# Layer 0 routed experts: the token permutation is inverted with one-hot products, and rows are gathered group by group inside the expert loop

### Which function is being tuned?

```python
shared = silu(xf @ sw1) @ sw2                        # 176 hidden units
scores = sigmoid(xf @ gate_w.T)                      # 16 experts in 4 groups
group_scores = top_k(scores.reshape(N, 4, 4), 2)[0].sum(-1)
masked = scores, zero outside the 2 best groups
tw, ti = top_k(masked, 2); tw = tw / (tw.sum(-1) + 1e-20)
out = shared + sum over the 2 chosen experts e of tw_e * (silu(xf @ w1[e]) @ w2[e])
```

### Which lines change?

The two blocks become one. Tokens are stored once, unsorted, to `tokens` in DRAM. After `idx`, DVE splits each row number into a tile and a place, makes one-hot matrices of both, and 32 accumulating TensorE products turn them into `source`, the token held by every row. GpSimd then gathers four tiles at a time from `tokens` by `source`, two groups ahead of the loop. The zeroed DRAM list, the scatter and the plain row loads go. The squares of the context move from ScalarE to GpSimd; the scans are done in place on DVE ahead of the routing; the shared expert's products stand around the routing, its results are copied out of PSUM by ScalarE, and DVE adds `x_res` to them after `source`. Routing steps up to `idx`, the code of the experts, and the loop's own arithmetic are as before. The table of constants becomes 129 columns wider, with the row written out for every partition.

```diff
-        zeros = sb("zeros", [P, D])
         decay = sb("decay", [P, KC])
         kv = sb("kv", [P, KC, NB * P])
-        code = sb("code", [P, MAX_TILES0 // GROUP], mybir.dt.int32)
-
-        rows_in = nc.dram_tensor("expert_rows", [MAX_TILES0 * P, D], F32).ap()
...
+        at = np.cumsum([0, NB * E0, NB, MAX_TILES0, GROUP, 1, P, 1])
+        carry, fills, tile_no, places, one, part_no, own_part = (table[:, a:b] for a, b in zip(at, at[1:]))
+
+        dead = kv[:].rearrange("p c t -> p (c t)")
+        ends = np.cumsum([0, 2 * NB * P // 2, 2 * NB * MAX_TILES0])
+        in_part = dead[:, ends[0]:ends[1]].bitcast(BF16).rearrange("p (b t) -> p b t", t=P)
+        ids = dead[:, ends[1]:ends[2]].bitcast(BF16).rearrange("p (b k t) -> p b k t", k=2, t=MAX_TILES0)
+        without_x = xt
+        in_tile = sb("in_tile", [P, 2 * NB, MAX_TILES0], BF16)
+
+        tokens = nc.dram_tensor("tokens", [NB * P, D], F32).ap()
...
+        S_BANKS, H_BANKS, COUNTS, SCORES = (7, 2, 3, 0), ((0, 1), (4, 7)), 5, 6
...
             @block.sync
             def _(sp):
                 sp.dma_start(decay[:], ins["decay"]).then_inc(kv_loaded, 16)
                 sp.dma_start(kv[:], ins["ctx_t"].rearrange("(c p) t -> p c t", p=P)).then_inc(kv_loaded, 16)
-                sp.wait_ge(zeroed, 1)
-                sp.dma_start(rows_in.rearrange("(t p) d -> p t d", p=P), zeros[:].unsqueeze(1).broadcast_to([P, MAX_TILES0, D])) \
-                    .then_inc(rows_zeroed, 16)
                 sp.dma_start(w1_s[:], ins["l0m_sw1"].rearrange("(c p) h -> p c h", p=P)).then_inc(ws_loaded, 16)
                 sp.dma_start(w2_s[:], ins["l0m_sw2"].rearrange("(c p) d -> p c d", p=P)).then_inc(ws_loaded, 16)
+                sp.dma_start(tokens.rearrange("(b p) d -> p b d", p=P), x_res[:]).then_inc(tokens_stored, 16)
...
+            @block.gpsimd
+            def _(pool):
+                nc.gpsimd.memset(ones_b[:], 1.0).then_inc(ones_set, 1)
+                nc.gpsimd.memset(idx[:, :, NB:], 0)
+                nc.gpsimd.memset(a_tok[:], 0.0).then_inc(a_zeroed, 1)
+                pool.wait_ge(kv_loaded, 32)
+                for n in range(SQUARES):
+                    part = kv[:, n % KC, n // KC * BANK:(n // KC + 1) * BANK]
+                    nc.gpsimd.tensor_tensor(part, part, part, ALU.mult).then_inc(squared, 1)
+                pool.wait_ge(tokens_stored, 16)
+                pool.wait_ge(source_ready, 1)
+                for g in range(NT):
+                    need(pool, r_turned, g - 2, 2)
+                    for k in range(GROUP):
+                        pool.indirect_dma_start(r_tok[:, g % 2, k], None, tokens,
+                                                bass.IndirectOffsetOnAxis(source[:, g * GROUP + k:g * GROUP + k + 1], 0)) \
+                            .then_inc(rows_loaded[g % 2].sem, 16)
...
+                def turn_scans(j):
+                    need(pe, scanned, 2 * j + 1, KC)
+                    need(pe, s_copied, j - 4, 1)
+                    for b in range(2 * j, 2 * j + 2):
+                        for kc in range(KC):
+                            mm = pe.transpose(psum[:, S_BANKS[j % 4], (b % 2 * KC + kc) * P:(b % 2 * KC + kc + 1) * P],
+                                              kv[:, kc, b * P:(b + 1) * P], ident[:])
+                    mm.then_inc(s_turned.sem, 1)
+
+                def raise_shared(g):
+                    for c in range(HC):
+                        need(pe, silu_done, g - 2, c + 1)
+                        for kc in range(KC):
+                            mm = pe.matmul(psum[:, H_BANKS[g % 2][c]], w1_s[:, kc, c * P:(c + 1) * P], xt[:, kc, g * BANK:(g + 1) * BANK],
+                                           start=kc == 0, stop=kc == KC - 1)
+                        mm.then_inc(hidden.sem, 1)
+
+                def lower_shared(g):
+                    need(pe, silu_done, g, HC)
+                    for k in range(2):
+                        need(pe, x_copied, g - 1, k + 1)
+                        for j in range(2):
+                            for c in range(HC):
+                                mm = pe.matmul(psum[:, 2 + k, j * D:(j + 1) * D], silu_s[:, g % 2, c, (2 * k + j) * P:(2 * k + j + 1) * P],
+                                               w2_s[:, c], start=c == 0, stop=c == HC - 1)
+                        mm.then_inc(shared.sem, 1)
...
+                for j in range(NB // 2):
+                    turn_scans(j)
+                pe.wait_ge(ws_loaded, 32)
+                need(pe, s_copied, NB // 2 - 1, 1)
+                raise_shared(0)
+                raise_shared(1)
+                lower_shared(0)
+
                 pe.wait_ge(marked, 1)
...
-                for kc in range(KC):
-                    nc.scalar.square(kv[:, kc], kv[:, kc]).then_inc(squared, 1)
...
-                nc.gpsimd.memset(zeros[:], 0.0).then_inc(zeroed, 1)
...
-                def load_rows(u):
-                    need(sp, r_turned, u.num - 2, 2)
-                    sp.dma_start(r_tok[:, u.slot], rows_in[bass.ds(u.num * GROUP * P, GROUP * P)].rearrange("(k p) d -> p k d", p=P)) \
-                        .then_inc(rows_loaded[u.slot].sem, 16)
...
-                sp.wait_ge(scattered, 2 * NB * 16)
-                for s in range(2):
-                    load_rows(Unit(0, s, 2))
...
-                for b in range(NB):
-                    for n in range(2):
-                        pool.indirect_dma_start(rows_in, bass.IndirectOffsetOnAxis(idx[:, n, b:b + 1], 0), x_res[:, b], None) \
-                            .then_inc(scattered, 16)
-                pool.wait_ge(scattered, 2 * NB * 16)
...
+                pe.matmul(psum[:, COUNTS, 0:NB * E0], before[:], flat, start=True, stop=True)
+                pe.matmul(psum[:, COUNTS, NB * E0:2 * NB * E0], ones_b[:], flat, start=True, stop=True).then_inc(counted, 1)
+
+                raise_shared(2)
+                lower_shared(1)
+                raise_shared(3)
+                lower_shared(2)
+
+                pe.wait_ge(ids_low, 1)
+                pe.wait_ge(ids_high, 1)
+                for n in range(2 * NB):
+                    if n % (2 * NB // FOUND) == 0:
+                        pe.wait_ge(part_found, n // (2 * NB // FOUND) + 1)
+                    mm = pe.matmul(psum[:, SCORES, 0:2 * MAX_TILES0], in_part[:, n], ids[:, n].rearrange("p k t -> p (k t)"),
+                                   start=n == 0, stop=n == 2 * NB - 1)
+                mm.then_inc(inverse, 1)
+                lower_shared(3)
...
+                def silu_shared(g):
+                    need(act, shared, g - 2, 2)
                     for c in range(HC):
-                        need(act, hidden, u.num, c + 1)
-                        need(act, shared, u.num - 1, 2)
-                        nc.scalar.activation(silu_s[:, c], psum[:, c], ACT.Silu).then_inc(silu_done.sem, 1)
+                        need(act, hidden, g, c + 1)
+                        nc.scalar.activation(silu_s[:, g % 2, c], psum[:, H_BANKS[g % 2][c]], ACT.Silu).then_inc(silu_done.sem, 1)
+
+                def copy_shared(g):
+                    for k in range(2):
+                        need(act, shared, g, k + 1)
+                        nc.scalar.copy(without_x[:, k, g * BANK:(g + 1) * BANK], psum[:, 2 + k]).then_inc(x_copied.sem, 1)
...
+                with act.Fori(0, NB // 8) as i:
+                    for off in range(4):
+                        copy_scans(Unit(i, off, 4))
+                silu_shared(0)
+                silu_shared(1)
+                copy_shared(0)
+                silu_shared(2)
+                copy_shared(1)
+                silu_shared(3)
+                act.wait_ge(tile_found, 1)
+                nc.scalar.activation(ids[:, :, 1], in_tile[:], ACT.Copy, scale=own_part).then_inc(ids_low, 1)
+                copy_shared(2)
+                copy_shared(3)
...
+                dve.wait_ge(kv_loaded, 32)
+                for b in range(NB):
+                    dve.wait_ge(squared, KC * (b // 4 + 1))
+                    for kc in range(KC):
+                        at_b = kv[:, kc, b * P:(b + 1) * P]
+                        v.tensor_tensor_scan(at_b, decay[:, kc:kc + 1].broadcast_to([P, P]), at_b, 0.0, ALU.mult, ALU.add) \
+                            .then_inc(scanned.sem, 1)
...
+                step(lambda: v.tensor_scalar(at_int[:], rows[:], 1.0 / P, None, ALU.mult))
+                step(lambda: v.tensor_copy(at_tile[:, 0], at_int[:]))
+                step(lambda: v.scalar_tensor_tensor(at_tile[:, 1], at_tile[:, 0], -float(P), rows[:], ALU.mult, ALU.add))
+                step(lambda: v.tensor_scalar(below[:], at_tile[:, 1], 0.0, None, ALU.is_lt))
+                step(lambda: v.tensor_tensor(at_tile[:, 0], at_tile[:, 0], below[:], ALU.subtract))
+                step(lambda: v.scalar_tensor_tensor(at_tile[:, 1], below[:], float(P), at_tile[:, 1], ALU.mult, ALU.add))
```

(203 more changed lines are left out.)

217 lines of the change are left out of this document (22 added, 195 removed).

### What did one profiled run look like?

The page is one execution under the profiler, slowest core; times in us unless marked ns, Lnnn a source line. Parts: engine busy times, 40 slices in busy tenths (PEclk is TensorE's granted clock), DMA queues, the critical chain, the costliest instruction groups (busy, mean ns, idle before and its releaser), DMA issues. The chain is left out here.

```text
span 1050.5 us, 19209 instructions
## 1 busy us (share of the span) xinstructions
PE 830.6 (79%) x6562; PEld 568.6 (54%) x6563; DVE 623.2 (59%) x1315; ACT 440.1 (42%) x1004; POOL 416.0 (40%) x693
## 2 busy tenths in 40 slices
PE   3699989868878888876619599952877778999996
PEld 3466666523323333322206488842767666878885
DVE  6456776568787878886184111103676986555554
ACT  1133332317666666666313144422656644233221
POOL 4655443265656565633117300015667652010000
PEclk8699999959899888999759799985989898999999
DMA  3945733032222223210792333333211100000000
GB/s 103 217 81 114 189 71 63 28 94 75 68 74 77 72 68 84 63 49 2 253 366 106 105 120 120 120 120 103 71 36 56 31 1 1 1 21 1 21 22 20
DMA packets 90696, 86.27 MB, mean 82 GB/s; under 512 B 8713, under 2 KB 86497, under 8 KB 89905
## 3 DMA queue, kind: packets, MB, share of 16 engines
q1 hardware_dynamic: 87537, 76.77, 26.5%
q0 software_dynamic: 3072, 8.39, 2.5%
HBM read 39.98 MB, written 19.40 MB: 57 GB/s over the span
## 5 line engine op out<-in xcount | busy, mean ns | idle before, releaser
L1084 DVE TENSOR_REDUCE a_neg_max<-psum 128x2 f32<-128x512 f32 x256 | 165.8, 673 | 44.4 <-PE psum L973 43.5
L1036 ACT ACTIVATE stack<-psum 128x512 f32<-128x512 f32 x256 | 147.0, 596 | 67.5 <-PE psum L983 66.4
L973 PE MATMUL psum<-stack 64*128 64x256 bf16 x512 | 100.2, 294 | 22.1 <-DVE a_neg_max L1084 20.9
L1848 PE MATMUL psum<-by_token,a_w_parts 128*128 128x512 f32 x432 | 112.4, 409 | 0.0
L983 PE MATMUL psum<-stack 64*128 64x256 bf16 x512 | 99.3, 286 | 8.3 <-DMA stack<-a_max_rows 7.8
L1848 PEld LDWEIGHTS psum<-by_token,a_w_parts 128*128 128x128 f32 x432 | 82.5, 192 | 15.7
L947 PE MATMUL psum<-stack,a_v_pad 128*32 128x256 f32 x1024 | 86.4, 411 | 3.8 <-ACT a_max_rows L1011 1.7
L973 PEld LDWEIGHTS psum<-stack 64*128 64x128 bf16 x512 | 32.5, 98 | 98.2 <-DVE a_neg_max L1084 69.6
L578 DVE TENSOR_REDUCE neg_max<-psum 128x4 f32<-128x512 f32 x64 | 43.7, 685 | 50.2 <-PE psum L444 50.2
L1618 DVE COPY m_r_t<-psum 128x512 f32<-128x512 f32 x24 | 15.6, 686 | 86.0 <-PE psum L1529 86.0
L498 ACT ACTIVATE probs<-psum 128x512 f32<-128x512 f32 x64 | 38.6, 603 | 64.3 <-PE psum L423 64.3
(11 more groups left out here) (293 smaller groups left out, 1944.5 us busy)
## 6 DMA issues: line engine op xcount, KB each, us to landing
stack<-parts SPq DMA_DIRECT2D x48, 256.0 KB, 5.0
stack<-parts SPq DMA_DIRECT2D x96, 128.0 KB, 2.6
expert_rows<-m_zeros SPq DMA_DIRECT2D x1, 6144.0 KB, 25.7
m_r_tok<-expert_rows SPq DMA_DIRECT2D x12, 512.0 KB, 4.3
expert_results<-m_y_tok SPq DMA_DIRECT2D x12, 512.0 KB, 3.2
stack<-mask_scratch SPq DMA_DIRECT2D x32, 128.0 KB, 2.7
m_w<-in_l0m_w SPq DMA_DIRECT2D x1, 4096.0 KB, 22.5
m_w<-in_l0m_w SPq DMA_DIRECT2D x1, 2816.0 KB, 12.0
```

What stands on the lines that cost most here:

```text
L973: mm = pe.matmul(psum[:, B[n % 2], qc * T1:(qc + 1) * T1], head[:, 0, qc * P:(qc + 1) * P], head[:, 1], start=True, stop=True)
L1036: nc.scalar.activation(probs[:, (n ^ 1) % 8], psum[:, C[n % 2]], ACT.Exp).then_inc(exps.sem, 1)
L1084: nc.vector.tensor_reduce(neg_max[:, j, :, n % 2, n % 8 // 2], psum[:, B[n % 2]].rearrange("p (c t) -> p c t", t=T1), AX.X, ALU.max, negat ...
L1848: mm = pe.matmul(psum[:, (GATE, UP)[n][i % 2]].rearrange("p (b t) -> p b t", t=P), w_parts[:, wp, n, kc, t * P:(t + 1) * P], ht_parts[:, 4 ...
```

### How fast was the old version?

| stretch of the profiled execution, us | what happens | length | granted TensorE clock | TensorE busy |
|---|---|---|---|---|
| 505.3 to 546.0 | transposes, gate, routing | 40.7 | | |
| 553.0 to 589.7 | scatter; shared expert and scans beside it | 36.7 | 0.99 | 28.74 |
| 589.7 to 698.3 | expert loop | 108.6 | 0.94 | 98.33 |

### Faster or slower?

The edit saved 2.3% of the run time.

The changed kernel takes 1031.07 us, the median of four runs (1029.66 to 1034.27); before, 1057.75 us, also of four runs (1049.55 to 1058.91). The ratio is 0.9767 with a 95% interval of 0.9734 to 0.9800: faster by 21 to 28 us. The profiled execution took 1029.93 us, with a span of 1028.0 us.

A forecast was written before the change was run, and what follows sets the result against it. The prediction took the routing, scatter and first group's load to bound the time before the expert loop. 47.8 - 22 - 3 - 2 gave 21 us net gain, plus 1 to 2 us in the loop: 1036 us, range 1030 to 1044.

The forecast's parts named there:

- the routing, the scatter and the first group's load: Before the expert loop: one chain sets the time, with 47.8 us between the row numbers and the loop.
- inversion and first gathers: Between row numbers and loop: inversion, TensorE's shared-expert finish and four gathers with landing take 22 us instead of 47.8.
- The one-hots: In the inversion on DVE: making the one-hot matrices costs about 9 us.
- the small steps, last product and copies: In the inversion: small steps, the last product and two copies add about 2 us.
- The 3 us for TensorE finishing a shared-expert lowering first: Before the inverse products: TensorE must finish the shared expert's third lowering, estimated to cost 3 us more.
- The gathers: Ahead of the loop: four gathers at the scatter's pace and a landing like the scatter's make 7 to 8 us.
- squares and scans ahead of the routing: Ahead of routing on DVE: eight GpSimd squares at 1.3 us each and the last scans delay it about 3 us.
- DVE's eight additions: Before the loop's first copy: eight DVE additions of 0.69 us each make that copy about 2 us later.
- one block boundary less and a warmer start of the loop: At the loop's start: one block boundary goes and the clock may be warmer, worth another 1 to 2 us.
- the gathers of the later groups: In the loop: four gathers need about 5 us of GpSimd against some 8.2 of TensorE per group, so stay hidden.
- The forecast slow case: In the loop: four gathers taking over 11 us lose over 30 us, total about 1068 us; chance of slower 0.04.

### Why was the prediction right, and where a term was off?

The main cause is shown. The time before the expert loop fell because two things that stood one behind the other, or that hid one another, both left its way. The 32-DMA scatter (about 41 us) was replaced with 10.6 us of inversion and 8.3 us for the first four gathers, and the shared expert's 29 us of TensorE work, until then hidden behind the scatter, moved beside the routing and the inversion. With the shared expert put back behind the inversion the kernel took 1055.87 us (ratio to before 0.9991, 0.9965 to 1.0017); with the old scatter put back and the shared expert left early, 1060.36 us (1.0055, 1.0025 to 1.0085), both against nineteen executions of the kernel before with a median of 1055.60 us; with both changes, 1031.07 us (0.9767, against 1057.75). So as kernels neither half gains anything, while together they bring the loop's start 22.6 us forward. Both half kernels also pay for the scans ahead of the routing, about 6.5 us. Counted from the row numbers to the loop's first copy on DVE, which leaves that out, there were 49.1 us before, 48.2 with the early shared expert alone, 44.9 with the new permutation alone and 20.0 with both: the halves are worth 0.9 and 4.1 us, and together 29.1.

The forecast was 1036 us, range 1030 to 1044, against a measured 1031.07. Point by point:

- That the routing, the scatter and the first group's load are the chain that sets the loop's start: right. It was 47.95 us from the row numbers to the first transposes, and is 18.85.
- That inversion and first gathers would take 22 us: too much by 3. The one-hots cost 8.2 us (from 556.15 to 564.31; 9 forecast), the small steps, last product and copies the other 2.4. The 3 us for TensorE finishing a shared-expert lowering first did not come: it finished that at about 561.5, and the last inverse products waited for DVE's one-hots. The gathers took 8.3 us against 7 to 8.
- That squares and scans ahead of the routing would delay it by about 3 us: this term was mis-sized, it measured 6.5 us at the row numbers. The forecast took the scans to keep up behind the squares and to leave only a last few. In fact a scan took 1.12 us instead of 0.32 while GpSimd squared, so only six of the 32 were done when it finished, and 26 stood ahead of the routing. With the squares left out the routing began 6.6 us earlier and the kernel took 1024.03 us; with the squares on DVE it began 1.6 us earlier, and the kernel took 1030.78 us, the same as the changed one.
- That DVE's eight additions would hold up the first group's copy by 2 us: they did not. They ended at 574.41, and the copy waited for the transposes until 574.57. The margin is only 0.16 us, so faster gathers alone would bring next to nothing: the copy would then wait for the additions.
- That one block boundary less and a warmer start of the loop would gain another 1 to 2 us: right in size. The loop gained 1.2 us, all of it in its first two groups (from the first transposes to the third there were 16.6 us before and are 15.3), at a granted clock of 0.78 instead of 0.69 over its first 14.3 us. The boundary is worth at most 0.9 us, and that lies in the 47.95 us counted above: with the old scatter in one block, 47.1 us lay between the row numbers and the first transposes.
- That the gathers of the later groups stay hidden: right. TensorE waited for a gather once, 5.0 us; GpSimd then waited 28.7 us for free slots. The forecast slow case (gathers that starve the loop, 1068 us) has nothing to show for it: full groups start 8.2 us apart before and after.

The errors of +3, +2 and -3.5 us nearly cancel, so that the sum came out as close as it did is partly luck. The forecast gain up to the loop's first copy was 21 us, and the measured one was 22.6. With the 1 to 2 us in the loop added, the forecast was 22.5 us; the two profiled executions differ by 22.3, and the medians by 26.7 (24.5 against the nineteen further executions of before). What lies between these figures is less than the spread of the kernel before, whose four runs went from 1049.55 to 1058.91 us.

### What carries over to other kernels?

Before shortening a long wait, list what runs in its shadow: here 29 us of TensorE work had to move first, or the shorter permutation would have bought 4 us instead of 29, less than the scans ahead of the routing cost. A scatter must be complete before the first tile of its result is read, while a gather by an inverted index needs only the first group, and the rest can hide in the loop that uses it. Handing elementwise SBUF work to GpSimd may be no help to DVE while DVE itself runs operations with two SBUF inputs; here doing the squares on DVE was no slower.

### What did the runs show of the hardware that was not expected?

- A `tensor_tensor_scan` of 128x128 in fp32 starts every 0.32 us when alone (its own duration reads 0.39 to 0.40), and every 1.12 us while GpSimd runs a 128x512 tensor-tensor in SBUF. The GpSimd operation loses little: it starts every 1.00 us alone and every 1.11 us beside the scans.
- A 128x512 square in place takes DVE 0.68 us and GpSimd 1.04 to 1.15 us, so GpSimd's part in it could save at most about 5 us of DVE's time (8 x 0.64, the pace of DVE's squares). Against that stand 4.8 us for the turns taken (6 x 0.8) and 2.15 us in which DVE waited for the first two squares; the difference fits the 1.6 us by which the routing began earlier with the squares on DVE.
- Thirty-two products of a 128x128 by a 128x96 in bf16 that invert the list of 4096 row numbers need only about 2.1 us of TensorE; making their one-hot operands on DVE takes 8.2 us, four times that.
